# Decoder block on one core: PSUM banks of queries and state outputs, order of the mixer products, place of VectorE's tables

**Trace summary.** How to read it: one execution, slowest core, us unless ns; L and a number is a source line. 1 busy time by engine, 2 the same in 40 slices (tenths; PEclk the granted TensorE clock), 3 DMA queues, 4 the chain that set the end, 5 groups by cost and what they waited for, 6 DMA issues and landing times.

```text
span 327.6 us, 4803 instructions
## 1 busy us (share of the span) xinstructions
PE 239.4 (73%) x1543; PEld 190.2 (58%) x1543; DVE 186.9 (57%) x592; ACT 146.7 (45%) x277; POOL 152.7 (47%) x205
## 2 busy tenths in 40 slices
PE   2988998899878889999995210127789999999100
PEld 2754544656444757999993100013789999999100
DVE  2445355667774657856675477782144456864163
ACT  3462310544384735565322361300357887874015
POOL 6396511552525302555222079204779895443333
PEclk9999999999999999999998555555799999999755
DMA  6941031008073653720000499801433836542376
GB/s 196 294 56 34 1 73 26 1 0 183 9 151 92 124 119 70 173 48 2 3 0 1 117 354 413 311 1 33 111 107 108 230 50 136 123 48 35 33 255 256
DMA packets 33690, 35.84 MB, mean 109 GB/s; under 512 B 10370, under 2 KB 25986, under 8 KB 33410
## 3 DMA queue, kind: packets, MB, share of 16 engines
q1 hardware_dynamic: 30242, 31.21, 34.0%
q0 software_dynamic: 3072, 4.26, 7.5%
q10 hardware_dynamic: 352, 0.07, 0.1%
HBM read 18.16 MB, written 8.45 MB: 81 GB/s over the span
## 4 chain that ended last, share of the span: by engine, by line
PE 59%; DVE 19%; ACT 7%; DMA 5%; issue 5%; POOL 3%; SPq 1%; ACTq 0%; DVEq 0%; POOLq 0%
PE bank L1055 13%; PE bank L1285 8%; PE bank L1440 7%; PE bank L1235 4%; DVE junk L1736 4%; PE bank L1272 3%; PE bank L1140 3%; PE bank L1218 2%; PE bank L1204 2%; PE bank L1248 2%; DMA X<-in_x 2%; ACT bank L1007 2%; PE bank L1149 2%; DMA Y<-summed_rows 1%; POOL rstd L734 1%
## 5 line engine op out<-in xcount | busy, mean ns | idle before, releaser
L733 POOL TENSOR_SCALAR var_eps<-mean_var 128x1 f32<-128x1 f32 (+1 forms) x36 | 8.6, 239 | 89.7 <-DVE mean_var L1612 89.7
L799 POOL DMA_INDIRECT summed_rows<-OUT,idx x16 | 26.6, 1664 | 22.4 <-DMA summed_rows<-OUT,idx 11.3
L1285 PEld LDWEIGHTS bank<-VB,PT 128*128 128x128 f32 x256 | 32.4, 191 | 1.9 <-issue 0.4
L1285 PE MATMUL bank<-VB,PT 128*128 128x34 f32 x256 | 31.2, 268 | 0.0
L1055 PE MATMUL bank<-FTH,WUH 128*128 128x256 f32 x96 | 28.3, 295 | 2.7 <-DVE FTL L1844 2.7
L1055 PE MATMUL bank<-FTL,WUH 128*128 128x256 f32 x96 | 27.5, 286 | 0.0
L1055 PE MATMUL bank<-FTH,WUL 128*128 128x256 f32 x96 | 27.4, 286 | 0.0
L788 POOL DMA_INDIRECT XG<-routed_rows,idx x16 | 15.5, 968 | 23.1 <-DVE idx L1804 18.6
L1619 DVE TENSOR_REDUCE NMF<-bank 128x8 f32<-128x512 f32 x32 | 21.8, 681 | 7.6 <-PE bank L1248 7.5
L1007 ACT ACTIVATE bank<-bank,b_up_c 128x256 f32<-128x256 f32 (+1 forms) x48 | 19.5, 447 | 13.3 <-PE bank L1055 13.3
L1440 PE MATMUL bank<-WDH,MH 128*128 128x256 f32 x80 | 23.1, 288 | 1.3 <-DVE ML L1828 1.3
(11 more groups left out here) (287 smaller groups left out, 699.1 us busy)
## 6 DMA issues: line engine op xcount, KB each, us to landing
WDR<-in_L_ffn_W_down SPq DMA_DIRECT2D x8, 640.0 KB
QS<-QH SPq DMA_DIRECT2D x32, 128.0 KB, 3.1
WUR<-in_L_ffn_W_up SPq DMA_DIRECT2D x4, 682.0 KB, 5.2
routed_rows<-X SPq DMA_DIRECT2D x2, 1056.0 KB, 10.3
X<-in_x SPq DMA_DIRECT2D x4, 512.0 KB, 6.0
QS<-QL SPq DMA_DIRECT2D x16, 128.0 KB, 3.0
summed_rows<-X SPq DMA_DIRECT2D x2, 1024.0 KB, 9.2
Y<-summed_rows SPq DMA_DIRECT2D x8, 256.0 KB, 5.0
```

The lines of the kernel that those rows point to most:

```text
L799: pool.indirect_dma_start(summed, bass.IndirectOffsetOnAxis(ap=idx[:, 2 * e + h:2 * e + h + 1].bitcast(U32), axis=0), OUT[:, (2 * e + h) % ...
L1285: last = pe.matmul(o[:, j * 34:(j + 1) * 34], PT[m % 2][:, j, s * P:(s + 1) * P], VB[:, m // 2, j].rearrange("p h d -> p (h d)"), start=Tr ...
```

**Old kernel.**

| | us |
|---|---|
| median of 3 runs (lowest 329.31, highest 333.13) | 329.8 |
| the profiled execution's own time | 329.4 |
| its span | 327.6 |
| TensorE matmuls busy in the span | 239.4 (73%) |
| VectorE busy | 186.9 (57%) |
| ScalarE busy | 146.7 (45%) |
| GpSimd busy | 152.7 (47%) |

**Reference program.**

```python
u = x @ W_in + b_in
gate = sigmoid(x @ W_gate + b_gate)
h = scan(h @ A + u_t @ Bm)                       # state, 64 wide
y = (h @ C.T + u @ D.T) * gate
x = layernorm(x + y @ W_out + b_out)
Q = heads(x @ Wq + bq); K = heads(ctx @ Wk + bk); V = heads(ctx @ Wv + bv)
att = softmax(Q @ K.T / sqrt(16)) @ V
x = layernorm(x + att @ Wo + bo)
# then: softmax of router logits, top k tokens of each expert, two products with silu, scatter, layernorm
```

**Modification.** The two state-output products of blocks 2 and 3 go to banks 4 and 5 instead of 2 and 3, one gate half to bank 4 instead of 3, both query halves to bank 1 instead of 4 and 5. In a unit the mixer product is issued ahead of a block's transpositions. A maxima product waits for its own query half in high form on ScalarE, not for both halves moved by VectorE. ScalarE copies the transposed maxima first into row group 0 of the stacked queries and then to `NMT`, from which row group 1 is copied. The ten parts of VectorE's tables move from units -5 to 0 to the ends of units 19 to 24.

```diff
-        TABLES_AT = {-5: (0, 1), -4: (3, 2), -3: (4,), -2: (5, 6), -1: (7, 8), 0: (9,)}
+        TABLES_AT = {19: (0, 1), 20: (3, 2), 21: (4,), 22: (5, 6), 23: (7, 8), 24: (9,)}
         GATE_UNITS = {-1: (4, 5), 2: (6,), 3: (7,)}
-        GATE_BANKS = (2, 3, 2, 3, 2, 3, 4, 5)
+        GATE_BANKS = (2, 3, 2, 4, 2, 3, 4, 5)
+        Y_BANKS = ((2, 3), (2, 3), (4, 5), (4, 5))
+        Q_BANK = 1
...
-                product(("y", n, c), 2 + c)
+                product(("y", n, c), Y_BANKS[n][c])
...
-                    product(("q", block_of(g - c, "q"), c), 4 + c)
+                    product(("q", block_of(g - c, "q"), c), Q_BANK)
...
-                        act.activation(NMT[0:32, n % 2, :], bank[0][0:32, :], ACT.Copy).then_inc(moved[0], 1)
-
-                        wait_moved(act, ("nmt", n))
                         if n == 0:
                             act.wait_ge(ks_in, KS_IN)
                             act.wait_ge(km_made, 4)
                             act.wait_ge(w_lo, 3)
                         elif n >= 2:
                             wait_filled(act, ("sc", n - 2, 1))
-                        for j in range(2):
-                            act.activation(QS[KQ:P, n % 2, j, :], NMT[0:32, n % 2, :].bitcast(F32), ACT.Copy)\
-                                .then_inc(qm_made, 1)
+                        act.activation(QS[KQ:P, n % 2, 0, :], bank[0][0:32, :], ACT.Copy).then_inc(qm_made, 1)
+                        act.activation(NMT[0:32, n % 2, :], bank[0][0:32, :], ACT.Copy).then_inc(moved[0], 1)
+                        wait_moved(act, ("nmt", n))
+                        act.activation(QS[KQ:P, n % 2, 1, :], NMT[0:32, n % 2, :].bitcast(F32), ACT.Copy)\
+                            .then_inc(qm_made, 1)
...
                 if s == 0:
-                    wait_moved(pe, ("q", n, 0))
-                    wait_moved(pe, ("q", n, 1))
+                    pe.wait_ge(q_hi, KC * n + c + 1)
                 o = turn(("mx", t, c))
...
             for g in UNITS:
+                if live(g, "z1"):
+                    mixer_out(g - LAG["z1"])
                 if block_of(g, "x1t") is not None:
                     transposed(block_of(g, "x1t"))
-                if live(g, "z1"):
-                    mixer_out(g - LAG["z1"])
...
                 if live(g, "z1"):
                     mean_variance(1, z1)
-                for part in TABLES_AT.get(g, ()):
-                    masks(part)
...
                 if live(g, "z2"):
                     add(2, z2, ("z2", z2))
                     statistics(2, z2, ("z2", z2))
-
+                for part in TABLES_AT.get(g, ()):
+                    masks(part)
```

More of the change, by code:

```diff
@@ L1204, in state_output @@
                     pe.matmul(o[:, :], W1[:, c * P:(c + 1) * P], HU[:, n * BLK:(n + 1) * BLK], start=True, stop=True)\
-                        .then_inc(filled[2 + c], 1)
+                        .then_inc(sem_filled(("y", n, c)), 1)
             state_output(0)
@@ L1590, in gated @@
                     wait_moved(dve, ("gate", 2 * n + c))
-                    dve.tensor_tensor(G[:, n, c], bank[2 + c][:], G[:, n, c], ALU.mult).then_inc(moved[2 + c], 1)
+                    dve.tensor_tensor(G[:, n, c], bank_of(("y", n, c))[:], G[:, n, c], ALU.mult)\
+                        .then_inc(sem_moved(("y", n, c)), 1)
             gated(0)
```

**Effect.** Change in run time: -2.8%.

| | before | after |
|---|---|---|
| median, us | 331.07 (10 runs; 329.8 in the 3 above) | 320.17 (10 runs) |
| the profiled execution's own time / its span, us | 329.4 / 327.6 | 319.05 / 317.2 |
| TensorE matmuls busy, us | 239.4 (73%) | 236.2 (74%) |
| VectorE busy, us | 186.9 (57%) | 185.3 (58%) |

The ratio of the times is 0.9722, 95% interval 0.9686 to 0.9759: 2.8% faster, 7.9 to 10.3 us of 329. The few runs far above the others are left out of every ratio here.

What follows compares the result with a forecast made beforehand. The prediction took TensorE to bound the attention stage, though not yet everywhere, with idle time in its earlier stretches. Its terms, 2.3 + 1.5 + 2.4 + 1.4 = 7.6 us, took 329.8 to 322.2 us, range 318.5 to 327.0.

Steps and rivals of the forecast that it cites:

- First stretch: Attention before 62.4 us: moving VectorE's tables and the third gate half's bank wins 2.3 of 2.50 us TensorE idle.
- The tables cost nothing in their new place: Between 137 and 161 us TensorE sets the pace, VectorE busy 14.80 of 24.00 us: tables there should cost nothing.
- Second stretch: 77.8 to 93.4 us: mixer product fills a wait, maxima product needs only its own query half; 1.5 of 2.21 us.
- Third stretch: 93.4 to 108 us: the queries' own bank removes waits of 1.16 and 0.79 us; 2.4 of 3.08 us won.
- Last block: Last attention block: the scores' wait for the low part of the queries, 1.44 us, goes whole; counted as 1.4 us.
- The way to no gain: Second query half waits for the first's low part, 1.44 us in four blocks; only 2.3 us won: 333.3 us.
- The stage's gain reaches the end whole: After the attention: what follows is fed from TensorE's end, so the full 7.6 us should reach the end.

**Why the time came out near the forecast, though some of the reasons did not.**

The main cause is the PSUM bank of the queries. In the kernel before, scores and queries took turns in two banks, so a query product waited for ScalarE's exponential (1.16 and 0.48 us) and a score for VectorE's low part of the queries, what the high form that ScalarE makes leaves over (0.79 and 1.44 us). One of these waits in the timeline of the kernel before, the second query product of block 2:

```profile
103.10 1.98 PE L1235 MATMUL bank<-X,WQ 128*128 128x512 f32 x4 [0.48 <-ACT PT L900]
```

With the queries moved to bank 1 in the kernel before, and nothing else changed, the time fell from 329.45 to 325.84 us, ratio 0.9886 (0.9822 to 0.9949), of a whole change of 0.9722 (0.9686 to 0.9759): about 3.8 us of 8.5 us by the traces or 9.2 us by the ratio. The Trainium skill, "Perfetto Trace Analysis", section "Matmuls", advises that independent matmul groups rotate through different PSUM banks, so that one group's evacuation overlaps the next group's matmuls; the trace agrees in that none of these four waits, 3.87 us, is left, though two scores now wait 0.90 and 0.27 us for an exponential to leave their own banks.

Bank 1 is not the queries' alone, though the prediction called it that. The second half of each transposed block passes through it too, so the first query product of a block now waits until ScalarE has copied both halves. With the queries moved to bank 1 alone, that product started 0.36 us later in block 0 than before; with the queries put back among the scores in the changed kernel, it waited 0.64 instead of 1.03 us there. A bank that the queries share with nothing was not tried.

Point by point, the gain along the attention was 8.49 us where the prediction added up 7.6 us (320.17 us measured, 322.2 forecast, range 318.5 to 327.0).

- *First stretch, 2.3 us: the tables leave VectorE and a gate half leaves the bank that VectorE frees late.* Right: 2.57 us at the first query product, counted like all that follows from a common product ahead of the attention. With the tables put back alone that product starts 1.65 us later, and with the gate half and the late state outputs put back alone 1.25 us later.
- *The tables cost nothing in their new place.* Right: there TensorE is busy 23.98 of 24.00 us before and after, with VectorE at 14.80 and 17.23 us.
- *Second stretch, 1.5 us: the mixer product fills the wait ahead of the transpositions, and the maxima product waits only for its own query half.* The size came out, 1.45 us, by luck: this step failed in its reasons. (From the first query product to that of block 2 the gain grows by 2.41 us, and 0.96 us of that is the 1.16 us that block 2's queries waited for an exponential, where they now wait 0.20 us for the transposed block.) With the mixer product put back behind the transpositions the kernel took 320.32 us and lost 0.35 us up to block 2's queries: moved ahead, the product no longer covers ScalarE's copy of the transposed block, and 1.03 us of idle time came up there, some 0.4 us of it by the shared bank 1. With the maxima's old wait put back the kernel took 320.32 us too and lost 0.40 us up to there, since the next score waits for the copied maxima anyway. More than half of the stretch, 0.8 us, is the new banks of the late state outputs, which the prediction did not name for it: with these and the gate half put back a maxima product waited 0.35 us for VectorE's gating, and block 2's queries started 2.09 us later, 1.25 us of it by the gate half.
- *Third stretch, 2.4 us for the queries' own bank.* Right in the waits, under-sized by 0.4 us: those 0.96 us and 1.84 us more between the first query products of blocks 2 and 3 make 2.80 us. About 0.2 us of that is the maxima product's: with its old wait put back the loss grew from 0.40 to 0.59 us over these products.
- *Last block, 1.4 us.* It gave 1.67 us between the two query products of block 3.
- *The way to no gain: the second query half waits in the shared bank for the low part of the first, 1.44 us in each block.* It did not come, if narrowly: in block 2 VectorE ends the low part at 95.75 us and TensorE starts the second half at 95.86 us with no idle time, since the mixer product, scores and maxima stand between the halves.
- *The stage's gain reaches the end whole.* Right: the last value products end 9.08 us earlier in the two traces, 0.58 us of which lie ahead of the attention. The profiled spans differ by another 1.5 us behind it, with the first expert products at a granted clock of 0.61 before and 1.00 after; nothing in the change accounts for that, and the changed kernel with the maxima's old wait put back also had them at 0.61.

Left open: the new order of the copies of the transposed maxima was not tried alone. Its score still waits 0.98 us for the copy in block 1, against 1.07 us before.

**What to carry to other kernels.**

A wait that is named in the trace is worth its length only if nothing else would hold the same instruction, or the next one, as long: 3.87 us of bank waits gave 3.8 us net, while 1.71 us of maxima waits gave 0.6 us and a reordering that filled three waits gave 0.4 us. Put such a part back alone and compare the start of a product further down, counted from a common point, as medians a few microseconds apart do not size it. And an undo can collide with another part of the change (2.67 us here), so the part should also be tried alone on the kernel before. And before a product moves to another bank, look up what else passes through that bank: here it was the block that the product itself reads.

**What the runs showed of the hardware.**

TensorE's clock fell for a moment in the attention of two executions, and not in those of the kernels before and after. Windows of the kernel with the queries' bank alone, ahead of and in that stretch:

```profile
101.00:108.50 7.50, 5.91 (x28) 3.81 (x28) 5.78 (x15) 5.09 (x10) 3.01 (x7) 1.00 0.34 72
108.50:112.00 3.50, 3.50 (x19) 3.46 (x18) 1.58 (x5) 1.61 (x4) 0.02 (x1) 0.56 1.01 198
```

of the kernel with the tables put back:

```profile
98.00:105.50 7.50, 6.24 (x30) 4.16 (x29) 6.17 (x17) 5.48 (x11) 3.49 (x7) 1.00 0.34 75
105.50:109.00 3.50, 3.50 (x19) 3.45 (x18) 1.58 (x5) 1.68 (x5) 0.00 (x0) 0.57 0.99 197
```

and of the like stretches in the kernel after, where it kept 1.00:

```profile
95.00:102.50 7.50, 6.52 (x31) 4.36 (x29) 6.78 (x17) 5.49 (x10) 4.03 (x7) 1.00 0.31 68
102.50:106.00 3.50, 3.17 (x24) 2.78 (x23) 1.54 (x5) 2.85 (x7) 0.76 (x2) 1.00 0.96 192
```

The engine had been busy 5.91 and 6.24 of 7.50 us ahead of it, and was busy throughout while the clock was near its lower level (1.2 of 2.4 GHz): the 3.50 us cost about 1.5 us, an estimate from 3.50 us at 0.56. The clock kept 1.00 after 6.52 of 7.50 us busy in the kernel after, and after 5.40 of 7.00 us in the kernel before, so the busy time ahead does not tell the cases apart, and why the clock fell in these two stays open. A trace can thus be 1.5 us longer in a stretch whose program is the same.

ScalarE's load of the exponential's table stands in front of the scores' first pair; in the kernel after:

```profile
88.85 1.28 ACT L902 ACT_TABLE_LOAD   x1
90.14 1.08 ACT L902 ACTIVATE PT<-bank 128x512 f32<-128x512 f32 x2
```

It took 1.28 us, and TensorE waited 0.90 us behind it at 90.88 us; of the nine waits that the timeline of the kernel after names between 60 and 120 us, eight hang on ScalarE. The Trainium skill, "ScalarE: Activation LUTs", section "What ACT_TABLE_LOAD costs", gives about 1283 ns for the load itself, and the trace agrees.
